# Projection stage of an RWKV layer: other places for weight loads, unit loads and LayerNorm applications, and the first LayerNorm shared by two engines

## The diff under test

- Loads of wo, fwr and the first two tiles of fwk are issued by GpSimd at the ends of its work for chunks 2, 3, 4 and 5, one each, and no longer all during chunk 0.
- The load of the first unit of the next pair is issued from chunk 1 on behind the third store of k and v, and no longer behind the second store of r.
- ScalarE applies LayerNorm to tiles 0 and 1 of the next chunk before the first two exponentials of k (was: after them), and to tiles 2 and 3 before the third (was: after the fourth).
- In chunk 0 VectorE takes the statistics of row tiles 2 and 3 and applies them; ScalarE keeps tiles 0 and 1. The k mixes of chunk 0 come before its v mixes.
- Numbers of the semaphores follow from this.

```diff
@@ a_sync
                 if p == 1 and i >= 1:
                     w_store(e, u)
+                if p == 2 and 1 <= i < NA - 1:
+                    w_load(e, a_unit(i + 1))
...
-                    if p == 1:
-                        w_load(e, a_unit(i + 1))
+                    if p == 1 and i == 0:
+                        w_load(e, a_unit(1))
@@ a_gpsimd
-        for p in range(2):
-            a_factors(e, p)
+        a_factors(e, 0)
+        for s in range(2):
+            e.wait_ge(A_v0, 2 * s + 2)
+            ln_rstd(e, s, A_p0, 2 * s)
+        a_factors(e, 1)
         a_factors(e, 2)
-        a_factors(e, 3)
-        e.dma_start(wo_sb, wo_h.rearrange("(c p) o -> p c o", p=128)).then_inc(w_o, 16)
-        for j in range(2):
-            fwk_load(e, j)
-        e.dma_start(fwr_sb, fwr_h.rearrange("(c p) o -> p c o", p=128)).then_inc(w_fr, 16)
...
             a_carry_ln(e, i)
+            if i == 2:
+                e.dma_start(wo_sb, wo_h.rearrange("(c p) o -> p c o", p=128)).then_inc(w_o, 16)
+            elif i == 3:
+                e.dma_start(fwr_sb, fwr_h.rearrange("(c p) o -> p c o", p=128)).then_inc(w_fr, 16)
+            elif i in (4, 5):
+                fwk_load(e, i - 4)
...
             if i < NA - 2:
+                a_factors(e, 2 * (i + 2) - 1)
                 a_factors(e, 2 * (i + 2))
-                a_factors(e, 2 * (i + 2) + 1)
@@ a_transpose
-        e.wait_ge(A_ap, 4 * i + 4)
+        e.wait_ge(A_ap, 4 * i + 2)
+        if i == 0:
+            e.wait_ge(A_a0, 2)
@@ a_vector
+        for s in range(2):
+            e.wait_ge(A_x[2 + s], 16)
+            e.bn_stats(bst[s][:, 0:6], xt4[2 + s][:, 0:512])
+            e.bn_stats(bst[s][:, 6:12], xt4[2 + s][:, 512:1024]).then_inc(A_v0, 1)
+            e.wait_ge(A_v0, 2 * s + 1)
+            e.bn_aggr(agg[s], bst[s]).then_inc(A_v0, 1)
+        for s in range(2):
+            e.wait_ge(A_p0, 2 * s + 2)
+            e.tensor_scalar(xt4[2 + s], xt4[2 + s], agg[s][:, 0:1], rstd[s], ALU.subtract,
+                            ALU.mult).then_inc(A_a0, 1)
         for dc in range(DC):
             if dc % 2 == 0:
                 a_delta(e, 0, dc // 2)
             a_mix(e, 0, dc, "k", A_mk)
+        for dc in range(DC):
             a_mix(e, 0, dc, "v", A_mv)
@@ a_sums, a_apply
-        n = 4 * i + q
+        n = ln1_tile(i, q)                # q in chunk 0, else 4 * i + q - 2
@@ a_scalar
-        for q in range(4):
+        for q in range(2):
             a_sums(e, 0, q)
-        for q in range(4):
+        for q in range(2):
             a_apply(e, 0, q)
...
+            if more:
+                a_apply(e, i + 1, 0)
+                a_apply(e, i + 1, 1)
             a_exp_k(e, i, 0)
             a_exp_k(e, i, 1)
             if more:
-                a_apply(e, i + 1, 0)
-                a_apply(e, i + 1, 1)
+                a_apply(e, i + 1, 2)
+                a_apply(e, i + 1, 3)
             if i >= 1:
                 w_recip(e, u)
             a_exp_k(e, i, 2)
             a_exp_k(e, i, 3)
-            if more:
-                a_apply(e, i + 1, 2)
-                a_apply(e, i + 1, 3)
```

More of the change, by code:

```diff
@@ L145, in build @@
     A_tp, A_ev, A_cy = sem("A_tp"), sem("A_ev"), sem("A_cy")
+    A_v0, A_p0, A_a0 = (sem("A_" + n) for n in ("v0", "p0", "a0"))
     A_dn, A_mk, A_mv, A_mr = sem("A_dn"), sem("A_mk"), sem("A_mv"), sem("A_mr")
@@ L559, in a_vector, with ln1_tile @@
                 w_ratio(e, u + 3)
+    def ln1_tile(i, q):
+        return q if i == 0 else 4 * i + q - 2
     def a_sums(e, i, q):
@@ L565, in a_sums @@
             e.wait_ge(A_ev, 8 * i)
-        n = 4 * i + q
-        if q > 0 or i >= 1:
+        n = ln1_tile(i, q)
+        if n > 0:
             e.wait_ge(A_st, 2 * n)
```

## What the kernel has to compute

```python
xn = layer_norm(x, ln1_w, ln1_b)
lx = time_shift(xn)                       # the row before, zero at the start
k = (xn * time_mix_k + lx * (1.0 - time_mix_k)) @ w_key
v = (xn * time_mix_v + lx * (1.0 - time_mix_v)) @ w_value
r = (xn * time_mix_r + lx * (1.0 - time_mix_r)) @ w_recept
out = wkv(exp(time_decay), time_first, k, v)       # recurrence over the tokens
x = x + (out * sigmoid(r)) @ w_output
xn2 = layer_norm(x, ln2_w, ln2_b);  lx2 = time_shift(xn2)
fk = (xn2 * f_time_mix_k + lx2 * (1.0 - f_time_mix_k)) @ f_w_key
fr = (xn2 * f_time_mix_r + lx2 * (1.0 - f_time_mix_r)) @ f_w_recept
x = x + sigmoid(fr) * (square(relu(fk)) @ f_w_value)
# then two post-norms and a gated FFN (w_gate, w_up, w_down)
```

## Baseline

| what | before |
|---|---|
| median of 3 runs | 2757.8 us |
| profiled execution, its own time | 2758.56 us |
| its span, slowest core | 2757.0 us |
| TensorE (PE) busy, share of the span | 2555.5 us, 93% |
| VectorE (DVE) / ScalarE (ACT) busy | 1292.4 us / 864.2 us |
| stretch 0 to 22 us: DMA share, GB/s | 0.95, 184 |
| stretch 22 to 60 us: DMA share, GB/s | 1.10, 200 |
| stretch 60 to 125 us: DMA share, GB/s, PE clock | 1.07, 227, 0.86 |
| stretch 177 to 228 us (one chunk): PE / DVE / ACT busy | 46.92 / 40.94 / 30.74 us |
| the same stretch: DMA share, PE clock | 0.59, 0.97 |

### Its profile

The page is one execution under the profiler, slowest core; times in us unless marked ns, Lnnn a source line. Parts: engine busy times, 40 slices in busy tenths (PEclk is TensorE's granted clock), DMA queues, the critical chain, the costliest instruction groups (busy, mean ns, idle before and its releaser), DMA issues.

```text
span 2757.0 us, 46055 instructions; the slowest of 8 cores (2733.0 to 2757.0 us)
## 1 busy us (share of the span) xinstructions
PE 2555.5 (93%) x16896; PEld 1677.3 (61%) x16896; DVE 1292.4 (47%) x1816; ACT 864.2 (31%) x1236; POOL 240.4 (9%) x568
## 2 busy tenths in 40 slices
PE   4699995499999999998999999999999999999998
PEld 2244442276767777775444444777777777777775
DVE  4587884478787878341434444222222222222222
ACT  6356651366666666552000000111111111111110
POOL 2112120101111111100000000000000000000000
PEclk9899998799999999999999999999999999999999
DMA  9956557855555555756898987801111111111100
GB/s 197 225 200 214 190 187 188 183 191 182 178 202 178 199 188 188 185 124 152 259 259 245 258 249 230 194 26 57 43 39 39 39 39 39 47 39 49 55 35 31
DMA packets 275055, 401.51 MB, mean 146 GB/s; under 512 B 49552, under 2 KB 151952, under 8 KB 274832
## 3 DMA queue, kind: packets, MB, share of 16 engines
q1 hardware_dynamic: 208848, 253.85, 29.3%
q0 software_dynamic: 25088, 46.14, 11.2%
q10 hardware_dynamic: 40896, 98.58, 9.6%
HBM read 276.87 MB, written 159.38 MB: 158 GB/s over the span
## 4 chain that ended last, share of the span: by engine, by line
PE 79%; DMA 9%; DVE 4%; ACT 4%; issue 3%; ACTq 0%; SPq 0%; DVEq 0%; POOL 0%; POOLq 0%
PE psum L1259 24%; PE psum L820 13%; PE psum L1131 12%; PE psum L1273 12%; PE psum L457 8%; PE psum L837 4%; DMA arena<-fk_d 4%; PE psum L859 2%; DMA arena<-w_d 2%; DMA w_d<-arena 1%; DMA arena<-x 1%; PE psum L443 1%; PE psum L1120 1%; PE psum L877 1%; DMA arena<-y_d 1%
## 5 line engine op out<-in xcount | busy, mean ns | idle before, releaser
L1259 PE MATMUL psum<-arena 128*128 128x256 bf16 x6144 | 674.6, 273 | 4.1 <-DVE arena L1162 4.1
L1259 PEld LDWEIGHTS psum<-arena 128*128 128x128 bf16 x6144 | 601.8, 98 | 77.8 <-issue 4.5
L820 PE MATMUL psum<-arena 128*128 128x256 bf16 x4096 | 482.2, 280 | 43.7 <-ACT arena L994 42.4
L820 PEld LDWEIGHTS psum<-arena 128*128 128x128 bf16 x4096 | 409.8, 100 | 106.5 <-issue 47.3
L1131 PE MATMUL psum<-arena 128*128 128x512 bf16 x1920 | 420.5, 382 | 18.0 <-DMA arena<-fk_d 18.0
L457 PE MATMUL psum<-arena 128*128 128x512 bf16 x1536 | 354.0, 388 | 40.1 <-ACT arena L596 27.0
L1285 ACT ACTIVATE arena<-psum 128x512 bf16<-128x512 f32 x192 | 114.6, 597 | 841.5 <-PE psum L1259 841.5
L1291 DVE SCALAR_TENSOR_TENSOR arena<-psum,arena 128x512 bf16<-128x512 f32 x192 | 132.9, 692 | 505.9 <-PE psum L1259 501.8
L1131 PEld LDWEIGHTS psum<-arena 128*128 128x128 bf16 x1920 | 188.6, 98 | 249.9 <-issue 27.8
L1273 PE MATMUL psum<-arena 128*128 128x512 bf16 x1536 | 334.0, 379 | 0.0
L457 PEld LDWEIGHTS psum<-arena 128*128 128x128 bf16 x1536 | 152.6, 100 | 218.8 <-issue 58.3
(11 more groups left out here) (93 smaller groups left out, 1882.9 us busy)
## 6 DMA issues: line engine op xcount, KB each, us to landing
w_d<-arena SPq DMA_DIRECT2D x96, 512.0 KB, 4.1
arena<-w_d SPq DMA_DIRECT2D x64, 768.0 KB, 6.1
arena<-x SPq DMA_DIRECT2D x68, 512.0 KB, 8.8
fk_d<-arena ACTq DMA_DIRECT2D x128, 256.0 KB, 5.0
arena<-fk_d SPq DMA_DIRECT2D x32, 1024.0 KB, 9.8
x_tm<-arena ACTq DMA_DIRECT2D x32, 512.0 KB, 2.6
arena<-x_tm SPq DMA_DIRECT2D x32, 512.0 KB, 10.7
y_tm<-arena ACTq DMA_DIRECT2D x32, 512.0 KB, 6.8
```

The source lines that it names most:

```text
L820: ins = e.matmul(fkb[2 * (g % 2) + j // 2][:, :, j % 2, :], fwk_sb[g][:, kc, j * 128:j * 128 + 128], mk2[i % 2][:, kc, :], start=(kc == 0) ...
L1259: ins = e.matmul(bank[2 * (n % 2) + w][:, 256 * j:256 * j + 256], (wg_sb, wu_sb)[w][:, kc, hc * 128:hc * 128 + 128], yf[i % 2][:, kc, :], ...
```

## A guess before measuring

The prediction took TensorE to bound the projection stage, the gain being waits removed: 27 us (hole) + 29 us (six chunks) - 4 us (weight loads) = 52 us, giving 2705 us with later stages untouched; range 2683 to 2736 us.

## Measured

The edit saved 1.5% of the run time.

The changed kernel takes 2712.28 us (median of four runs, 2710.9 to 2714.43). Against the kernel before the ratio is 0.9849, 95% interval [0.9824, 0.9874], so it is 1.5% faster, some 42 us. Ratios leave disturbed runs out, plain medians don't (that of the kernel before stands at 2823.38 us beside this result, because two of its four runs were disturbed). Measured again later, beside two other kernels, the same code took 2703.29 us, ratio 0.982 [0.9801, 0.984].

The account below looks back on a forecast made before the run.

Parts of the forecast that it names:

- the pause in each chunk: Projection stage, each chunk: TensorE waits 2.90 us for LayerNorm applications, which moving them into ScalarE's idle time should remove.
- The hole: Between chunks 0 and 1: without chunk 0's weight loads the first scan ceases to bind; chunk 1 comes some 27 us sooner.
- the earlier start: Start of the projection stage: about 3 us earlier, counted within the some 27 us by which chunk 1 comes sooner.
- The chunks: Projection stage: moved applications and earlier unit load cut chunks from about 50.8 to 46 us; six give about 29 us.
- The bound put on a chunk: Each chunk of the projection stage: VectorE's 40.94 us of work limits the gain, so a chunk should take 46 us.
- The price of the weight loads: Chunks 2 to 5: weight loads compete with row loads, whose sums stand between the exponentials of r; 4 us in all.
- The strongest way to the other side: Weight loads hold up row loads and stores in four chunks by about 15 us each; about 2765 us, no separate chance.

Follow-up runs that it names:

- the first stage on zeros: The changed kernel with the first stage's normalised rows multiplied by zero at the evacuation, every instruction and transfer kept; 2716.25 us, ratio 0.9843.

## Looking back

### Why the prediction was wrong in its terms, though its sum came near

The forecast was 2705 us, made of three terms: about 27 us from closing the hole between chunks 0 and 1 (a wait of 22.5 us) by taking weight loads out of chunk 0, about 29 us from chunks of 46 in place of 50.8 us, and 4 us lost to the weight loads in their new places. The change was measured twice, at 2712.28 us (ratio to the kernel before 0.9849) and at 2703.29 us (0.982).

**The steps that failed.** The 4 us for the weight loads were 11.0 us on core 0 in the second measurement. The granted clock of TensorE had no term, and in the first measurement its fall took some 13 us from chunks 1 to 5 (five times 2.7 us, an estimate from the rows named below). And the pause in each chunk was given to the place of the LayerNorm applications, where the late unit load made it. That the sum came within 8 us is in part luck: the wait for y at the end of the stage, which no term held either, shrank by 7.4 and 8.2 us on the other side.

**The main cause of the gain** is that the unit load is asked for earlier, which makes the move of the weight loads pay. With the unit load alone put back the changed kernel took 2741.32 us, where the full change, timed beside it, took 2703.29 us: 38 of its 50 us hang on this load. Neither half does it alone. Chunk lengths in us, from the first transposes that TensorE makes in each chunk on core 0, with the measured ratio:

| kernel | chunk 0 | 1 | 2 | 3 | 4 | 5 | ratio |
|---|---|---|---|---|---|---|---|
| before | 73.6 | 48.8 | 50.9 | 50.8 | 50.8 | 50.6 | 1 |
| weight loads alone moved | 50.3 | 50.9 | 63.0 | 60.5 | 52.8 | 53.9 | 1.0025 |
| unit load alone moved | 71.1 | 45.5 | 45.5 | 45.5 | 45.5 | 45.5 | 0.9929 |
| all but the unit load | 47.0 | 47.2 | 61.1 | 59.6 | 53.1 | 52.4 | 0.9957 |
| all but the weight loads | 77.4 | 44.9 | 44.9 | 44.9 | 44.9 | 44.9 | 0.9914 |
| all but the applications | 51.8 | 45.8 | 52.5 | 53.0 | 47.5 | 45.8 | 0.9842 |
| the change, first time | 49.5 | 48.5 | 49.4 | 50.3 | 47.8 | 47.6 | 0.9849 |
| the change, second time | 51.0 | 44.9 | 50.6 | 50.2 | 44.9 | 44.9 | 0.982 |

**The hole: right in size, wrong as a term of a sum.** The forecast was that without the weight loads of chunk 0 the first scan (VectorE's recurrence) ceases to bind, and that chunk 1 comes some 27 us sooner. The first transposes of chunk 1 came at 107.7 and 105.7 us in place of 133.5, 25.8 and 27.8 us sooner, of which the earlier start (18.8 and 18.4 for 22.1 us) is 3.3 to 3.7 us, as forecast. But with the weight loads alone moved the kernel took 2760.88 us against 2755.67: chunk 0 lost 23 us and chunks 2 and 3 grew by 22 us, because the scan then waited up to 16.8 us for its unit there. The forecast added this gain to the others as if it stood by itself; it does so only with the unit load moved.

**The chunks: right direction, wrong owner and wrong bound.** The forecast gave the 2.90 us pause before the transposes to the late applications of LayerNorm on ScalarE, and only the wait for an exponential to the scan. The unit load alone brought the chunk from 50.8 to 45.5 us, with the applications left where they were; their wait in chunk 2 fell to 0.35 us. They were late because the exponentials ahead of them waited for VectorE (8.2 us in chunk 2), which stood 4.9 us there at the scan; with the unit load moved that wait is gone. The other parts bring 45.5 to 44.9 us. With the unit load in place and the weight loads spread, putting the applications back left a ratio of 0.9842 and 10.6 us of waits for them, where the change had 0.9849 and 0.982; their move is worth nothing by the first of these and some 6 us by the second, and the intervals overlap, so that it gains anything is not shown. The bound put on a chunk, 46 us by VectorE's 40.94 us of work, was not one: chunks of 44.9 us were run with TensorE busy throughout. So five chunks gave some 27 us before losses, near the 29 us that the forecast had for six.

**The price of the weight loads: the term that was mis-sized.** It was set at 4 us in all. In the second measurement chunks 2 and 3, in which wo and fwr (2048 KB each as bf16, 30.2 and 28.7 us from issue to landing) travel, took 50.6 and 50.2 us against 44.9 us: 5.7 + 5.3 = 11.0 us on core 0, and 5.0 to 10.0 us on cores 1, 4 and 6. Chunks 4 and 5, with loads of half that size, show none of it, and with the weight loads back in chunk 0 all five chunks took 44.9 us. Of the 5.7 us of chunk 2, 3.7 us are TensorE's waits and 1.7 us the 24 products behind them, which took 7.03 in place of 5.34 us, the first 3.4 us of them at a granted clock of 0.53, near the lower of the two levels (1.2 GHz). The path, by the waits, was that of the forecast, row loads whose sums stand ahead of the exponentials, and beside it a store that VectorE waited for 7.2 us. In the first measurement these two chunks were only 1.8 and 2.7 us longer than chunk 5; why the price was less there is not shown.

**The strongest way to the other side** was weight loads that cost 15 us in each of four chunks. It did not come, but only because the unit load had moved: with that undone two chunks took 61.1 and 59.6 us, and the kernel 2741.32 us.

**What the forecast had no term for.** In the first measurement the granted clock fell to 0.81 to 0.82 for 14 to 16 us of each of the chunks 0 to 5 on core 0, with no wait before it. A stretch of 112 products took 27.03 us in place of 24.34, 2.7 us a chunk; chunk 5 took 47.6 us where it took 44.9 us in the second measurement, which had no such stretch. The two times differ by 9 us. On the other side, TensorE's wait for y at the end of the stage fell from 28.0 to 20.6 us in the first measurement and to 19.8 us in the second; why is not shown.

For the second measurement on core 0 the account closes: 27.8 us up to the first transpose in chunk 1; 16.4 us in chunks 1 to 5 (252.0 to 235.6 us), which is the 27 us from shorter chunks less the 11.0 us of the weight loads; and 9.7 us from there to the first product behind the wait for y, 8.2 us of them that wait. Together this is 53.9 us; the spans differ by 55.4 us (2757.0 to 2701.6).

### What to carry to other kernels

Before the gain of moving a large load is added up, look at what it will stand beside: here the loads that left one hole opened another of 13 us two chunks on, until the small read that the recurrence waits for was issued earlier. A pause that the trace puts down to one engine's work may only be passed on by it; follow what that engine waited for, one step further back, before its work is moved. Such parts do not add up; price them together.

### What the runs showed of the hardware

In the profiled executions the same code ran parts of its long stretches of products at a granted clock of 0.81 to 0.82 in one measurement, and in the other at 1.00 but for what followed a wait, 2712 and 2703 us. 0.82 is neither of the two levels of 1.2 and 2.4 GHz, and TensorE was busy without a break before the clock fell (126 to 131 us) and while it was low. From 131 to 143 us all of cores 0 to 3 stood at 0.82, cores 4 to 7 at 0.91 to 0.95. The last stretch before the end of the stage, 352 to 408 us, had TensorE busy for all 56 us and a clock of 1.00, in the execution that showed 0.82. With the weight loads put back into chunk 0, cores 6 and 7 were held at 0.81 from 58 to 102 and from 156 to 205 us, while core 0, on the other die, was at 0.96 and 1.00. In the first measurement of the change cores 0 to 3 had a mean clock of 0.967 to 0.970, cores 4 to 7 one of 0.972 to 0.976. The Trainium skill, "TensorE: Matmul & The Clock Gate", section "Seeing it yourself", names a third state of 13/16 of the clock (81.2%) that a peak-current limiter sets for a whole die. The level, and that the four cores of one die fell together, agree with it. The same section has it held while the load lasts; here it ended after 14 to 16 us with TensorE still busy, and from 110 to 150 us of the second measurement all eight cores ran at 1.00 with TensorE busy for 39.3 us or more, so on this the measurement decides. What sets it off no run shows: the same code on full data ran both with it and without it, and the first stage on zeros without it. The two measurements may also have been made on different chips, and no run separates that from the rest.

The same skill, "DMA: Bandwidth & Descriptors", section "Queues, rings and completion order", says that each DMA engine takes turns between the queues that have work, a packet at a time. No trace here shows the turns themselves. The waits fit them: with the weight loads of another queue spread over chunks 2 to 5 and the unit load left where it was, the reads of units kept the scan waiting up to 16.8 us where they had kept it 4.9 us.
